# Batch whitening of 32 images: twelve-step phases regrouped into six rounds, block-diagonal chain products for a pair of images, half-row loads

### What is the reference?

```python
# x: (32, 256, 48, 48) f32; G = 32 groups; per image a 32 x 18432 matrix
x1 = x.reshape(N, C // G, G, H, W).transpose(0, 2, 1, 3, 4).reshape(N, G, -1)
mean = x1.mean(-1, keepdims=True)
xc = x1 - mean
cov = xc @ xc.transpose(0, 2, 1) / M + EPS * jnp.eye(G)
normA = jnp.linalg.norm(cov.reshape(B, -1), axis=1)[:, None, None]
Y, Z = cov / normA, I
for _ in range(10):                    # Newton-Schulz
    T = 0.5 * (3.0 * I - Z @ Y)
    Y = Y @ T
    Z = T @ Z
decorr = Z / jnp.sqrt(normA)
y = weight1 @ decorr @ xc + bias1      # back to (32, 256, 48, 48)
```

### What was edited?

The kernel is written anew around the same stages. A phase has six rounds of four slots. In a round TensorE does a covariance piece, a chain step, a second covariance piece, a chain step, a strip, a chain step, a strip and a chain step. A chain step is one product for both images: T, which is multiplied from the left, is kept as a 64 by 64 block-diagonal matrix, and Z too, so that the moving side of a step is 96 columns wide; the term 1.5 I is added on VectorE instead of in T. The step between two covariance pieces uses all 128 rows, with zeros in the lower ones. The gather of a pair is at the end of its own phase.

Loads are of half a row (1152 pixels), with a semaphore for each; ScalarE centres an image by those quarters about one image before its covariance, and only image 0 is centred before the phases. The small constants are loaded from ScalarE's queue at the start. VectorE does one transpose in each of 24 slots of a phase.

```diff
-PLACES = [1, 2] + list(range(4, STEPS + 2))
...
+ROW_PARTS = 2
+QUARTER = PIXELS // ROW_PARTS
+QUARTERS = HALVES * ROW_PARTS
...
+ROUNDS, SLOTS_A_ROUND = 6, 4
...
+STEP_AT = {1: NORM, 3: NEXT_0} | {t + 1: t for t in range(NEXT_0 + 1, SPREAD + 1)}
...
+YZ = G + Q
...
-        yz = sb("yz", [Q, 2, G])
-        t_mat = sb("t_mat", [Q, G])
+        yz = sb("yz", [P, YZ])
+        t_mat = sb("t_mat", [P, PAIR, G])
...
+            for n in range(IMAGES):
+                for p in range(QUARTERS):
+                    h, o = p // ROW_PARTS, p % ROW_PARTS
+                    if n >= SLOTS and o == 0:
+                        sp.wait_ge(stored[n % SLOTS][h], 16 * (1 + h) * (n // SLOTS))
+                    sp.dma_start(quarter_of(n, p), x_v[n, :, h, QUARTER * o:QUARTER * (o + 1)]).then_inc(
+                        loaded[n % SLOTS][p], 16)
...
-                pool.wait_ge(y_read, IMAGE_PIECES * n + pieces.stop + 2)
+                pool.wait_ge(y_read, IMAGE_PIECES * n + pieces.stop)
...
+            for b in range(BLOCKS):
+                if b < PAIR:
+                    act.dma_start(w_nat[G * b:G * (b + 1), :], weight[0]).then_inc(consts_in, 16)
+                act.dma_start(b_col[G * b:G * (b + 1), :], bias[0]).then_inc(consts_in, 16)
+            sum_shift(0)
+            copy_shift(0)
+            for p in range(QUARTERS):
+                centre(0, p)
+            sum_shift(1)
+            for c in range(PAIRS + 3):
+                for j in range(ROUNDS):
+                    before, f = (c - 2, 2 * j - 1) if j else (c - 3, FLAT - 1)
+                    if exists(before):
+                        output(before, f)
+                    if j == 1 and exists(c - 1):
+                        half_root(c - 1)
+                    n = PAIR * c + 1 + j // 3
+                    if n < IMAGES:
+                        if j % 3 == 0:
+                            copy_shift(n)
+                            centre(n, 0)
+                        centre(n, j % 3 + 1)
+                    if j == 0 and exists(c - 1):
+                        root(c - 1)
+                    if exists(c - 2):
+                        output(c - 2, 2 * j)
+                    if j % 3 == 2 and n + 1 < IMAGES:
+                        sum_shift(n + 1)
...
+                    link(nc.vector.tensor_scalar(y, cov[:], HALF_RN, 2.0, ALU.mult, ALU.mult))
                     link(nc.vector.scalar_tensor_tensor(
-                        out=yz[:, 1, :], in0=yz[:, 0, :], scalar=-0.5, in1=eye15[:], op0=ALU.mult, op1=ALU.add))
+                        out=factor, in0=y.unsqueeze(1).to_broadcast([Q, PAIR, G]), scalar=-0.5, in1=own,
+                        op0=ALU.mult, op1=ALU.mult))
+                    link(nc.vector.tensor_tensor(z, factor.rearrange("p m g -> p (m g)"), eye15[:], ALU.add))
                 elif t == NEXT_0:
-                    link(nc.vector.tensor_copy(yz[:, 0, :], following[:, 0, :]))
+                    link(nc.vector.scalar_tensor_tensor(out=y, in0=y, scalar=1.5, in1=following[:, 0:G],
+                                                        op0=ALU.mult, op1=ALU.add))
                 elif t < FOLD and (t - NEXT_0) % 2 == 1:
-                    link(nc.vector.scalar_tensor_tensor(out=t_mat[:], in0=product, scalar=-0.5, in1=eye15[:],
-                                                        op0=ALU.mult, op1=ALU.add))
+                    link(nc.vector.scalar_tensor_tensor(
+                        out=factor, in0=product.unsqueeze(1).to_broadcast([Q, PAIR, G]), scalar=-0.5, in1=own,
+                        op0=ALU.mult, op1=ALU.mult))
                 elif t < FOLD:
-                    first = 1 if t == FOLD - 1 else 0
-                    link(nc.vector.tensor_copy(yz[:, first:2], following[:, first:2]))
+                    first = G if t == FOLD - 1 else 0
+                    link(nc.vector.scalar_tensor_tensor(out=yz[0:Q, first:YZ], in0=yz[0:Q, first:YZ], scalar=1.5,
+                                                        in1=following[:, first:YZ], op0=ALU.mult, op1=ALU.add))
...
+            for k in range(8):
+                transpose(0, k)
+            dve.wait_ge(consts_in, 16 * (PAIR + BLOCKS))
+            nc.vector.transpose(w_t[:], w_nat[:]).then_inc(consts_ready, 1)
+            for c in range(PAIRS + 2):
+                for s in range(ROUNDS * SLOTS_A_ROUND):
+                    j = s // SLOTS_A_ROUND
+                    if s in STEP_AT and exists(c - 1):
+                        chain(c - 1, STEP_AT[s])
+                    if s == 9 and exists(c):
+                        covariance_out(PAIR * c)
+                    if s == 21 and exists(c):
+                        covariance_out(PAIR * c + 1)
+                    if s == 23 and exists(c):
+                        chain(c, GATHER)
+                    n = PAIR * c + (j + 2) // 3
+                    if n < IMAGES:
+                        transpose(n, (4 * j + 8) % TWELFTHS + s % SLOTS_A_ROUND)
...
+            def chain(c, t, rows):
+                pe.wait_ge(chain_dve, OPS_TOTAL * c + ops_needed(t))
+                y, z, both = yz[rows, 0:G], yz[rows, G:YZ], yz[rows, :]
+                factor = t_mat[rows].rearrange("p m g -> p (m g)")
+                if t == NORM:
+                    ins = nc.tensor.matmul(chain_ps[0:Q, C_NORM:C_NORM + 1], parity[0:Q].rearrange("p m g -> p (m g)"),
+                                           ROW, start=True, stop=True)
+                elif t == NEXT_0:
+                    ins = nc.tensor.matmul(chain_ps[0:Q, C_NEXT:C_NEXT + G], factor, y, start=True, stop=True)
+                elif t < FOLD and (t - NEXT_0) % 2 == 1:
+                    ins = nc.tensor.matmul(chain_ps[0:Q, C_PRODUCT:C_PRODUCT + G], z, y, start=True, stop=True)
+                elif t < FOLD - 1:
+                    ins = nc.tensor.matmul(chain_ps[0:Q, C_NEXT:C_NEXT + YZ], factor, both, start=True, stop=True)
+                elif t == FOLD - 1:
+                    ins = nc.tensor.matmul(chain_ps[0:Q, C_NEXT + G:C_NEXT + YZ], factor, z, start=True, stop=True)
...
+            shift_of(0)
+            shift_of(1)
+            for c in range(PAIRS + 2):
+                if c == 1:
+                    pe.wait_ge(consts_ready, 1)
+                for j in range(ROUNDS):
+                    s = SLOTS_A_ROUND * j
+                    if exists(c):
+                        covariance(PAIR * c + 2 * j // IMAGE_PIECES, 2 * j % IMAGE_PIECES)
+                    if s in STEP_AT and exists(c - 1):
+                        chain(c - 1, STEP_AT[s], slice(0, P) if exists(c) else slice(0, Q))
+                    ahead = PAIR * c + 1 + j // 3
+                    if j % 3 == 0 and 1 < ahead < IMAGES:
+                        shift_of(ahead)
+                    if exists(c):
+                        covariance(PAIR * c + (2 * j + 1) // IMAGE_PIECES, (2 * j + 1) % IMAGE_PIECES)
+                    for m in range(1, SLOTS_A_ROUND):
+                        if s + m in STEP_AT and exists(c - 1):
+                            chain(c - 1, STEP_AT[s + m], slice(0, Q))
+                        if m < 3 and exists(c - 2):
+                            output(c - 2, 2 * j + m - 1)
+                if exists(c):
+                    gather(c)
```

More of the change, by code:

```diff
@@ L195, in whiten @@
         block = ctx.enter_context(nc.Block())
[L198 to L233, removed]
+        def exists(c):
+            return 0 <= c < PAIRS
+        def quarter_of(n, p):
+            h, o = p // ROW_PARTS, p % ROW_PARTS
+            return xs[n % SLOTS][:, h, QUARTER * o:QUARTER * (o + 1)]
         @block.sync
@@ L236, in _ @@
         def _(sp):
[L237 to L247, removed]
@@ L286, in _ @@
         def _(act):
[L287 to L310, removed]
@@ L405, in covariance_out @@
[L405 to L416 removed]
+            nc.vector.tensor_scalar(shift_mat[:], eye_col[:].unsqueeze(1).to_broadcast([P, 2, G]),
+                                    -1.0 / (BLOCKS * SHIFT_PIXELS), None, ALU.mult).then_inc(shift_mat_ready, 1)
@@ new lines, in _, with transpose @@
+            then(nc.vector.tensor_scalar(eps_eye[:], eye_col[0:Q, :], EPS, None, ALU.mult))
+            then(nc.vector.tensor_scalar(eye15[:], eye[0:Q, 0:Q], 1.5, None, ALU.mult))
+            for i in range(PAIR):
+                then(nc.vector.tensor_copy(pick[:, i], eye[0:Q, G * i:G * (i + 1)].unsqueeze(1).to_broadcast([Q, 2, G])))
+            def transpose(n, k):
+                p, q, part = k * QUARTERS // TWELFTHS, k // 2, k % 2
+                if k % (TWELFTHS // QUARTERS) == 0:
+                    dve.wait_ge(centred, QUARTERS * n + p + 1)
+                if part == 0 and n > 0:
+                    dve.wait_ge(cov_done, IMAGE_PIECES * (n - 1) + q + 1)
+                h, at = k * TWELFTH // PIXELS, k * TWELFTH % PIXELS
+                nc.vector.transpose(xt[q][:, TILES // 2 * part:TILES // 2 * (part + 1), 0:CH],
+                                    xs[n % SLOTS][:, h, at:at + TWELFTH]).then_inc(transposed, 1)
@@ L515, in _ @@
```

(63 more changed lines are left out.)

349 lines of the change are left out of this document (103 added, 246 removed).

### What does the profiler show before the change?

One profiled execution on the slowest core, in us unless ns is written; L12 is line 12 of the kernel. 1 busy time (PEld: TensorE's weight loads), 2 busy tenths in 40 slices (PEclk: granted clock), 3 DMA queues, 4 the chain that ended last, 5 costly groups with the idle time before them and its releaser, 6 DMA issues.

```text
span 506.6 us, 17928 instructions
## 1 busy us (share of the span) xinstructions
PE 450.2 (89%) x7872; PEld 285.0 (56%) x7872; DVE 329.5 (65%) x1043; ACT 342.5 (68%) x450; POOL 56.6 (11%) x108
## 2 busy tenths in 40 slices
PE   3678899999999999999999999999999999888800
PEld 3667766666566666666656666666666556423200
DVE  6886567777877787877777877777777765321000
ACT  5674478887777787877778878888787744433800
POOL 0000001111111111111110111111111111110410
PEclk9795579999999999999999999999999989855855
DMA  8999707999899999999999999999998545635890
GB/s 344 371 420 423 314 3 226 345 361 353 315 340 340 351 337 360 374 380 365 323 363 363 341 376 349 372 340 347 379 361 270 178 153 172 187 119 141 265 285 11
DMA packets 19774, 152.17 MB, mean 300 GB/s; under 512 B 3056, under 2 KB 3056, under 8 KB 3696
## 3 DMA queue, kind: packets, MB, share of 16 engines
q0 software_dynamic: 9952, 75.50, 41.8%
q1 hardware_dynamic: 9744, 75.52, 40.7%
HBM read 75.51 MB, written 75.50 MB: 298 GB/s over the span
## 4 chain that ended last, share of the span: by engine, by line
PE 85%; DMA 2%; ACT 2%; DVE 2%; issue 2%; POOL 1%; SPq 1%; DVEq 0%; POOLq 0%
PE cov_ps L591 32%; PE y_ps L606 32%; PE chain_ps L566 6%; PE chain_ps L562 5%; DMA b_col<-bias 2%; PE shift_ps L525 2%; PE chain_ps L572 2%; ACT image L310 1%; PE chain_ps L541 1%; POOL y L272 1%; PE chain_ps L551 1%; PE chain_ps L574 1%; PE chain_ps L560 1%; PE chain_ps L564 1%; PE chain_ps L558 1%
## 5 line engine op out<-in xcount | busy, mean ns | idle before, releaser
L319 ACT ACTIVATE image<-y_ps,y_bias 128x768 f32<-128x768 f32 x192 | 172.2, 899 | 103.4 <-PE y_ps L606 91.8
L403 DVE STREAM_TRANSPOSE transposed<-image 128x384 f32<-128x384 f32 x384 | 213.5, 571 | 13.0 <-issue 2.0
L591 PE MATMUL cov_ps<-transposed 128*64 128x65 f32 x4608 | 188.4, 235 | 9.6 <-DVE transposed L403 7.3
L606 PE MATMUL y_ps<-image,apply_w 64*64 64x384 f32 x1536 | 180.5, 542 | 1.4 <-ACT image L319 0.9
L591 PEld LDWEIGHTS cov_ps<-transposed 128*64 128x64 f32 x4608 | 161.6, 146 | 18.5 <-issue 11.6
L310 ACT ACTIVATE image<-image,shift 128x1152 f32<-128x1152 f32 x128 | 158.1, 1246 | 1.5 <-DMA image<-x 0.5
L562 PEld LDWEIGHTS chain_ps<-yz 32*32 32x32 f32 x576 | 20.9, 106 | 91.7 <-DVE yz L455 54.2
L270 POOL DMA_DIRECT2D y<-image x34 | 19.4, 570 | 425.9 <-ACT image L319 425.9
L455 DVE COPY yz<-chain_ps 64x64 f32<-64x64 f32 x144 | 29.6, 206 | 45.2 <-PE chain_ps L566 39.2
L606 PEld LDWEIGHTS y_ps<-image,apply_w 64*64 64x64 f32 x1536 | 42.4, 138 | 24.5 <-ACT image L319 9.0
L451 DVE SCALAR_TENSOR_TENSOR t_mat<-chain_ps,eye 64x32 f32<-64x32 f32 x144 | 25.0, 174 | 30.3 <-PE chain_ps L562 28.6
(11 more groups left out here) (61 smaller groups left out, 155.6 us busy)
## 6 DMA issues: line engine op xcount, KB each, us to landing
image<-x SPq DMA_DIRECT2D x63, 1152.0 KB, 10.1
y<-image POOLq DMA_DIRECT2D x31, 1152.0 KB, 9.8
y<-image POOLq DMA_DIRECT2D x62, 576.0 KB, 11.0
image<-x SPq DMA_DIRECT2D x2, 576.0 KB, 4.2
y<-image POOLq DMA_DIRECT2D x3, 384.0 KB, 11.6
y<-image POOLq DMA_DIRECT2D x6, 192.0 KB, 11.3
w_nat<-weight SPq DMA_DIRECT2D x4, 4.0 KB, 10.4
b_col<-bias SPq DMA_DIRECT2D x4, 0.1 KB, 10.7
```

The costliest lines, as they stand in the source:

```text
L319: nc.scalar.activation(xs[slot_of(c, i)][:, :, STRIP * q:STRIP * (q + 1)], y_ps[:, q % 2, :, 0:STRIP], ACT.Identity, bias=y_bias[:, c % 2, ...
L403: nc.vector.transpose(dst, xs[slot_of(c, i)][:, h, of_half:of_half + PIECE // 2]).then_inc(transposed, 1)
L591: ins = nc.tensor.matmul(cov_ps[rows, i, 0:GRAM], xt[q][:, t, 0:WIDE * G], xt[q][:, t, 0:GRAM], start=q == 0 and t < columns, stop=q == IM ...
L606: ins = nc.tensor.matmul(y_ps[out_rows, q % 2, h, 0:STRIP], apply_w[rows, c % 2, i].rearrange("p k g -> p (k g)"), xs[slot_of(c, i)][rows, ...
```

### How fast was the old version?

| what | value |
|---|---|
| time, median of 3 (lowest to highest) | 498.11 us (497.77 to 507.7) |
| profiled execution: its span, the only time that it has | 506.6 us |
| TensorE (PE) busy, share of the span | 450.2 us, 89% |
| VectorE (DVE) busy | 329.5 us, 65% |
| ScalarE (ACT) busy | 342.5 us, 68% |
| one transpose on VectorE (L403), mean | 571 ns, 384 of them |
| read and written | 151.0 MB, 298 GB/s over the span |
| granted TensorE clock, mean | 0.899 |

### What was expected?

TensorE, busy 98.48 of 100 us, was taken to set the pace in thirteen full phases, with the DMA engines (97%) close. The sum was 498 - 14 (phases) - 10 (start) - 4 (half clock) = 470 us, range 450 to 491.

### Faster or slower?

New time over old: 0.927, so faster.

The changed kernel takes 468.38 us (median of 4, 462.93 to 476.81) where the kernel before, run beside it, takes 501.48 us: a ratio of 0.927, interval 0.913 to 0.940. On another chip it took 468.85 us (466.75 to 470.0) against 508.71 us, ratio 0.939 (0.933 to 0.946). Some executions of each kernel are a few per cent slower than its others, those of the kernel before most often, and every ratio here compares the fast ones alone, so it is not the quotient of the two medians beside it.

What follows compares the result with a forecast made beforehand.

Steps and rivals of the forecast that it cites:

- 14, 14 and nothing: Gains forecast: 14 us in thirteen full phases; at the start 10 us plus 4 us from half clock; nothing at the end.
- TensorE's phase: Full phases: 36 fewer tile-shape changes at 0.05 us save 1.8 us, less 0.3 us for wider products, giving about 24.7 us.
- The prediction's rival: Full phases: VectorE's round trip makes each of 24 slots wait; 27.5 us phases, about 511 us; slower by over 2%: chance 0.05.
- The neighbour on the DMA side: Full phases: DMA engines, busy 97%, need 25.4 us for 9.4 MB at 372 GB/s; phase taken as 25.1 us.
- earlier constants: Start: constants held VectorE's phases until 17.7 us; issuing them first and centring only one image ahead gains 10 us.
- less time at half clock: Start: phases there run partly at half clock; shorter stretches of them give some 4 us more.
- The end: After the full phases: the chain of the last pair is as long as before, so nothing is gained.

### Why was the prediction right?

The forecast was 470 us, 28 us less than before; measured were 468.38 us, 33 us less. The main cause is the one that it named. A chain step became one product of the same tile shape as its neighbours, so TensorE, which sets the pace in the thirteen full phases, changes shape some 36 times less in each. These phases give 22 us, the start 10 us, the end some 3 us at the same clock. The forecast had 14, 14 and nothing. The direction, the place and the mechanism were right; that the sum came so near owes something to luck, since its terms were off by 8 us one way, 4 us the other and 3 us again.

**TensorE's phase: mechanism right, size too small.** The prediction priced a change of tile shape at 0.05 us and took 36 of them, less 0.3 us for wider products, so 1.5 us a phase. With the step between two pieces put back on 64 rows (ten more changes a phase, nothing else) the shortest phase grew from 24.28 to 25.47 us, 0.12 us a change, and the kernel took 486.72 us. With a strip between the pieces again the phase grew to 26.35 us and the kernel took 499.0 us, with two products on 32 by 32 tiles for a step 27.39 us and 510.11 us. Form and order need each other: in one kernel the new order alone is worth 0.45 us a phase, the one product alone 1.49 us, both together 3.56 us. The number of products is not what the two-product form pays for: in the same place its two products took 0.18 us and one product of 64 rows 0.23 us. A repeat on the same tile is another matter: with each product issued twice the phase took 26.77 us and the kernel 505.51 us.

**A wait that the prediction did not have.** The phase of the changed kernel is shorter by 1.94 us (26.22 to 24.28 us), not by about 3.1, because ScalarE centres two quarters before the square root that the chain waits for, and TensorE stands still for 1.66 us. With the root between the two quarters the wait is 0.51 us, the phase takes 23.14 us and the kernel 455.0 us on a chip where the changed kernel took 468.85 us. The prediction's rival named VectorE's round trip as a possible wait in all 24 slots. Beyond the start of a phase VectorE was not in the way, and that part of a phase was not looked at. (The rival's 511 us does not add up from the prediction's own terms: thirteen phases of 27.5 us are 17 us more, which makes 515 us without the gains at the start and 501 us with them.)

**The neighbour on the DMA side was wrong.** The step "9.4 MB at 372 GB/s takes 25.4 us" read a busy share of 97% as nearness to a limit and rounded the phase up from 24.7 to 25.1 us. Phases of 23.14 us ran, and a stretch at 394 GB/s had the same share, 1.01, as one at 380. The mean phase came out at 24.99 us for other reasons. The wait makes the phase 1.14 us longer. On average 0.37 us more come from three phases with 3.4 us at half clock after that wait, and 0.34 us from phases where TensorE has a gap of its own. That the half clock comes from the wait is not shown by a run of its own, but three kernels with the early root have one such stretch in 39 full phases, and that one after a gap of 2.7 us. So the value was right and the reason for it was not: luck. The kernel before also had longer phases, a mean of 26.70 us where the prediction took one of 26.2 us, so a phase gained 1.7 us and thirteen of them 22 us, not 14.

**The start: 10 us, not 14, and mostly by the clock.** The prediction gave 10 us to earlier constants and to centring one image ahead, and 4 us to less time at half clock. Up to the first gather the profiled executions differ by 3.6 us. With only the constants moved, the kernel before gained nothing there; with constants and VectorE's setup moved, 1.8 us. VectorE had waited 1.41 us for constants, and not until 17.7 us. Between the first and the third gather they differ by 6.3 us more, with 34.1 us at half clock before and 17.1 us after. That is as much as the clock can explain (up to 8.5 us, an estimate from these numbers), though why it falls for less time was not separated. Half a row or a whole row to a load made no difference (469.45 us against 468.85 us, on two chips). Centring one image ahead was not tried alone.

**The end: "nothing" was not quite right.** From the last gather to the end it was 69.7 us before and 56.3 us after. The windows of the last chain and strips, before and after (PE, PEld, DVE, ACT, POOL busy; clock, DMA share, GB/s), show the granted clock:

```profile
436.90:470.00 33.10, 28.36 (x214) 10.13 (x216) 7.03 (x36) 12.25 (x16) 3.71 (x7) 0.52 0.47 144
```

```profile
404.70:436.00 31.30, 23.79 (x263) 9.79 (x262) 8.31 (x39) 20.22 (x26) 8.89 (x17) 1.00 0.83 252
```

Before, the strips ran at 1.2 GHz (1.56 us for a strip of 0.88 us). Another trace of the old scheme, the one with only its constants moved, stayed at 1.00 there and took 59.0 us:

```profile
442.40:475.00 32.60, 26.05 (x299) 9.24 (x296) 7.03 (x36) 21.28 (x26) 8.60 (x16) 1.00 0.76 227
```

At the same clock the end gains some 3 us, and 10 us hang on whether the clock falls. None of the nine traces of kernels with one product of 64 by 64 fell to half there before TensorE was done. Of five traces with two 32 by 32 products four did, the kernel before and it with its setup first for 34.1 us, and the two with the old products put back for 13.7 us. That fits the change as a help against it, but each is a single execution, and no run shows the cause.

### What carries over to other kernels?

- Put small products that a chain needs between large ones in the tile shape of the large ones, even at the price of zeros. Here each change of shape cost 0.10 to 0.15 us, and the gain came only when form and order both kept the shape.
- When a schedule is rewritten, follow the first few steps of a phase across all engines. One square root of 0.15 us behind a 1.25 us operation gave back 1.14 us of 3.1 in every phase.
- A busy share of DMA engines near 1 is not by itself a limit; compare what they move at that share in several kernels.

### What was not expected of the hardware?

- A product on 128 rows with zeros in half of them is cheaper than one on 64 rows between products on 128 (0.84 against 1.08 us for piece and step).
- Products and strips of one tile shape run interleaved: a step and its strip take 0.76 us with 32 columns where 0.98 us were needed with another shape.
- Two products on separate 32 by 32 tiles take no longer than one on 64 by 64 with the same 32 columns (0.18 against 0.23 us), but a second product on the same tile costs 0.12 us with 32 columns and 0.17 us with 96, though nothing waits for it. The Trainium skill, TensorEngine Tiling (Array Packing), section Instruction Overhead, tells of a fixed overhead of some 60 cycles for a matmul; the runs agree that a small product is not cheap in proportion (three times the columns, 1.4 times the time), though each of this kernel's products shows as two matmuls in the trace.
- The granted clock can fall to half in the end of one execution (0.52) and stay full in that of a nearly identical kernel (1.00), which moves the total by 10 us. In a full phase it fell for 3.4 us after TensorE had stood still for only 1.66 us, in 3 of 13 phases.
- TensorE has gaps of up to 3 us in its own issue, in some phases of each kernel, also with a quarter of the load traffic. All 103 of them over 0.2 us end 2.2 to 2.9 us after the start of a packet on the queue that carries its instructions.
